# A two-layer attention kernel: five late sums split between ScalarE and GpSimd, and a head in a new order

### What does this kernel compute?

```python
def layer(x, emb, mask):                       # per layer, weights left out
    xn = layernorm(x)
    q = softmax(heads(xn @ Wq + bq), over features of a head)
    k = softmax(heads(xn @ Wk + bk, masked), over tokens)
    v = heads((xn @ Wv + bv) with masked tokens zero)
    y = q @ (k.T @ v)
    scale, shift = split(silu(emb) @ W_emb + b_emb)
    h = layernorm(y) * (1 + scale) + shift
    return x + silu(h) @ W_out + b_out
```

### What was edited?

In the head:
- TensorE begins with fourteen products of a tile of zeros into a bank not yet used; the bias product of the weight rows moves from behind the two weight products to the front, and the transposes of item 0 go ahead of the key weight rows.
- SyncE issues the loads of the masks, of sequence 2, of the bias rows, of the conditioning terms and of the indicators; those of the last three groups but the bias rows were ScalarE's. SyncE's loads of the key weights and of the query and value weights come behind them. ScalarE loads the table of exponentials after two sequences and the identity.
- All engines have a new order of `first_steps`. VectorE takes the statistics of item 0 ahead of the folded columns, and the offset of item 0 ahead of the statistics of item 1. It also fills the tile of zeros.

In the middle, `x_offset` stands earlier in VectorE's `step`.

In the tail, for items 25 to 29 VectorE's `residual` is replaced: ScalarE copies the bank, scaled, to one of three SBUF buffers (space of the first layer's raw weights), which frees the bank, and GpSimd adds the copy to the sequence. `film_shift` of items 28 and 29 goes from VectorE to GpSimd. The lists of `last_steps` are put in a new order. The core of the diff:

```diff
-    SCALE_ON_DVE, SHIFT_ON_DVE = LAST - 2, LAST - 4
+    SCALE_ON_DVE, SHIFT_ON_DVE = LAST - 2, LAST - 2
+    COPIED = range(LAST - 7, LAST - 2)
+    COPIES = 3
+        def out_copy(a):
+            return part(w_raw[0], (a.index - COPIED.start) % COPIES, N)
...
 # SyncE, first_steps
                 load_column_terms()
+                load_masks()
+                load_group(2)
+                load_bias_rows()
+                load_cond()
                 load_k_weights()
-                load_masks()
                 load_qv_weights()
                 store_mask_rows()
-                load_bias_rows()
                 mask_row(at(0))
+                load_indicators()
...
 # ScalarE
+            def copy_out(a):
+                j = a.index
+                act.wait_ge(o_done, j + 1)
+                if j - COPIES in COPIED:
+                    act.wait_ge(*summed(j - COPIES))
+                nc.scalar.activation(out_copy(a), out_bank(a), ACT.Copy, scale=1.0 / OUT_SCALE).then_inc(o_copied, 1)
...
 # ScalarE, first_steps
                 load_group(1)
-                load_group(2)
-                load_cond()
+                exp_table()
+                x_normalise(at(0))
+                load_group(3)
+                cond_half_tanh()
                 load_embedding(0, 0)
+                turned_z_high(at(0))
                 load_embedding(0, 1)
                 load_embedding(0, 2)
-                exp_table()
                 load_embedding(0, 3)
-                load_indicators()
-                x_normalise(at(0))
-                load_group(3)
...
 # GpSimd
+            def add_copied_out(a):
+                j = a.index
+                pool.wait_ge(o_copied, j - COPIED.start + 1)
+                pool.wait_ge(x_plus_ready, j + 1)
+                pool.tensor_tensor(sequence_of(a), sequence_of(a), out_copy(a), ALU.add).then_inc(x_late, 1)
...
 # VectorE, first_steps
-                fold_columns(0)
                 x_statistics(at(0))
                 x_aggregate(at(0))
                 x_variance(at(0))
+                x_offset(at(0))
                 x_statistics(at(1))
-                x_offset(at(0))
+                x_aggregate(at(1))
+                fold_columns(0)
+                x_variance(at(1))
                 mask_rows()
...
 # TensorE
+            def unused_products(n):
+                pe.wait_ge(unused_made, 1)
+                for _ in range(n):
+                    mm(ps_g[:, :], unused[:, 0:P], unused[:, :], start=True, stop=True)
+            def qv_bias_product():
+                pe.wait_ge(consts_made, 1)
+                pe.wait_ge(bias_in, 16)
+                mm(qv_weight_row, bias_ones[:, :], bias_row[:, :], start=True, stop=False)
...
 # TensorE, first_steps
+                unused_products(10)
+                unused_products(4)
+                qv_bias_product()
+                turn_z(at(0))
                 k_weight_rows(0)
-                turn_z(at(0))
                 qv_weight_rows(0)
```

More of the change, by code:

```diff
@@ L222, in varied, with out_read, summed @@
             return (x_ve_early, j + 1) if j < X_VAR_ON_DVE else (x_ve_ready, j - X_VAR_ON_DVE + 1)
+        def out_read(j):
+            if j in COPIED:
+                return (o_copied, j - COPIED.start + 1)
+            return (x_new, j + 1 if j < COPIED.start else j + 1 - len(COPIED))
+        def summed(j):
+            return (x_late, j - COPIED.start + 1) if j in COPIED else out_read(j)
+        def out_copy(a):
+            return part(w_raw[0], (a.index - COPIED.start) % COPIES, N)
         def z_read(j):
@@ L278, in load_masks, with load_cond, load_indicators, load_sequences @@
                 load(m1r[:, :], mask1_row, mask_in)
+            def load_cond():
+                load(cond[:, :], cond_t, cond_in)
+                load(m0c[:, :], mask0_col, cond_in)
+                load(m1c[:, :], mask1_col, cond_in)
+            def load_indicators():
+                load(head_ind[:, :], indicators, const_in)
+            def load_sequences(first, n, sem):
+                load(x_all[:, first * N:(first + n) * N].rearrange("p (a t f) -> p a t f", a=n, t=T),
+                     x_dram[:, first:first + n], sem)
+            def load_group(i):
+                load_sequences(*X_GROUPS[i], x_in[i])
             def load_bias_rows():
@@ L644, in first_steps @@
                 load_group(1)
-                load_group(2)
-                load_cond()
+                exp_table()
+                x_normalise(at(0))
+                load_group(3)
+                cond_half_tanh()
                 load_embedding(0, 0)
+                turned_z_high(at(0))
                 load_embedding(0, 1)
                 load_embedding(0, 2)
-                exp_table()
                 load_embedding(0, 3)
-                load_indicators()
-                x_normalise(at(0))
-                load_group(3)
                 load_group(4)
-                load_rows(1)
[L657 to L666, removed]
+                k_weights_high(0)
+                load_group(5)
+                load_in_weights(1)
+                x_normalise(at(1))
+                qv_weights_high(0)
+                turned_z_high(at(1))
+                load_group(6)
+                load_rows(1)
+                film_parts_copy(0)
+                load_group(7)
+                v_masked(at(0), 0)
                 exp_k(at(0))
+                v_masked(at(0), 1)
                 x_normalise(at(2))
-                film_parts_copy(0)
-                v_masked(at(0), 1)
-                v_masked(at(0), 0)
+                x_normalise(at(3))
                 exp_k_turned(at(0))
-                x_normalise(at(3))
-                load_embedding(1, 1)
-                load_group(7)
                 exp_k(at(1))
                 turned_z_high(at(2))
+                v_masked(at(1), 0)
                 exp_q(at(0))
+                v_masked(at(1), 1)
+                load_embedding(1, 0)
                 film_rows(0)
-                v_masked(at(1), 0)
-                v_masked(at(1), 1)
                 exp_q_turned(at(0))
@@ L684, in first_steps @@
                 x_normalise(at(4))
+                exp_q(at(1))
                 turned_z_high(at(3))
+                load_out_weights(0)
+                exp_k(at(2))
                 z_high(at(4))
-                exp_k(at(2))
-                exp_q(at(1))
-                load_out_weights(0)
+                load_embedding(1, 1)
+                v_masked(at(2), 1)
                 v_masked(at(2), 0)
-                v_masked(at(2), 1)
                 exp_q_turned(at(1))
@@ L695, in first_steps @@
                 exp_q(at(2))
+                out_weights_high(0)
                 exp_k_turned(at(2))
-                load_embedding(1, 2)
-                out_weights_high(0)
                 exp_q_turned(at(2))
                 v_masked(at(3), 0)
+                load_out_weights(1)
                 v_masked(at(3), 1)
+                load_embedding(1, 2)
+                exp_k(at(3))
                 x_normalise(at(6))
+                exp_q(at(3))
+                half_tanh(at(0))
                 x_normalise(at(7))
+                load_group(8)
                 z_high(at(6))
-                exp_k(at(3))
+                v_masked(at(4), 1)
                 v_masked(at(4), 0)
[L707 to L710, removed]
                 exp_k_turned(at(3))
                 g_high(at(0))
-                exp_q(at(3))
-                load_out_weights(1)
+                z_high(at(7))
                 exp_k(at(4))
                 exp_k(at(5))
-                load_group(8)
+                half_tanh(at(1))
                 exp_q_turned(at(3))
-                half_tanh(at(1))
                 exp_q(at(4))
+                exp_k_turned(at(4))
+                g_high(at(1))
                 v_masked(at(5), 0)
-                g_high(at(1))
-                exp_k_turned(at(4))
                 exp_q_turned(at(4))
+                x_normalise(at(8))
                 v_masked(at(5), 1)
-                x_normalise(at(8))
+                half_tanh(at(2))
                 z_high(at(8))
                 exp_q(at(5))
+                exp_k(at(6))
+                v_masked(at(6), 0)
                 exp_k_turned(at(5))
-                exp_k(at(6))
                 v_masked(at(6), 1)
-                half_tanh(at(2))
-                v_masked(at(6), 0)
                 exp_q_turned(at(5))
+                load_embedding(1, 3)
                 g_high(at(2))
                 x_normalise(at(9))
+                load_group(9)
+                exp_k_turned(at(6))
+                exp_k(at(7))
                 z_high(at(9))
-                exp_k_turned(at(6))
-                load_group(9)
-                exp_k(at(7))
                 v_masked(at(7), 0)
@@ L793, in last_steps @@
                 g_high(at(27))
+                exp_q(at(31))
                 half_tanh(at(28))
-                exp_q(at(31))
+                copy_out(at(25))
```

(127 more changed lines are left out.)

139 lines of the change are left out of this document (56 added, 83 removed).

### Where does the old version spend its time?

How to read it: one execution, slowest core, us unless ns; L and a number is a source line. 1 busy time by engine, 2 the same in 40 slices (tenths; PEclk the granted TensorE clock), 3 DMA queues, 4 the chain that set the end, 5 groups by cost and what they waited for, 6 DMA issues and landing times.

```text
span 282.6 us, 8947 instructions
## 1 busy us (share of the span) xinstructions
PE 263.6 (93%) x2772; PEld 189.7 (67%) x2772; DVE 264.9 (94%) x872; ACT 217.9 (77%) x497; POOL 217.1 (77%) x294
## 2 busy tenths in 40 slices
PE   3889999999999999999999999999999999999665
PEld 2346767666777577777777767777777777776543
DVE  3679999999999998999999999999999999999983
ACT  1557987886787789887799989999999999797320
POOL 1056589999999999999999888888988886694230
PEclk9999999999999999999999999999999999999979
DMA  6995358974956887566559764595575699977863
GB/s 221 372 336 145 80 129 163 187 124 100 183 115 130 133 132 111 95 132 78 132 124 127 146 119 115 109 154 115 133 119 122 138 164 156 157 166 173 177 187 113
DMA packets 84929, 41.77 MB, mean 148 GB/s; under 512 B 65617, under 2 KB 79121, under 8 KB 84882
## 3 DMA queue, kind: packets, MB, share of 16 engines
q1 hardware_dynamic: 77794, 33.07, 62.1%
q10 hardware_dynamic: 7088, 8.13, 9.4%
HBM read 21.68 MB, written 4.29 MB: 92 GB/s over the span
## 4 chain that ended last, share of the span: by engine, by line
POOL 32%; PE 32%; issue 17%; DVE 8%; DMA 7%; ACT 2%; POOLq 1%; ACTq 0%; DVEq 0%; SPq 0%
PE ps_qv L1777 11%; POOL y_z L892 7%; POOL h_half L240 6%; POOL x_all L923 5%; PE ps_k L1758 5%; POOL h L245 4%; POOL y_rstd L867 4%; PE ps_eo L1812 4%; PE ps_y L1904 4%; POOL x_rstd L858 3%; PE ps_eq L1857 2%; DMA m_row<-mask_rows 2%; DMA x_all<-in_x 2%; DMA mask_rows<-m_add 2%; PE ps_eo L1795 2%
## 5 line engine op out<-in xcount | busy, mean ns | idle before, releaser
L1777 PE MATMUL ps_qv<-w_hi,zt_hi 128*128 128x512 f16 x128 | 48.8, 381 | 0.6 <-DVE q_sub L1273 0.5
L1777 PE MATMUL ps_qv<-w_hi,zt_lo 128*128 128x512 f16 x128 | 48.5, 379 | 0.0
L1777 PE MATMUL ps_qv<-w_lo,zt_hi 128*128 128x512 f16 x128 | 48.5, 379 | 0.0
L923 POOL TENSOR_TENSOR x_all<-x_all,row_b 128x512 f32<-128x512 f32 x32 | 41.2, 1289 | 0.3 <-ACT z L522 0.2
L867 POOL TENSOR_TENSOR y_rstd<-y_ve,neg_half 128x2 f32<-128x2 f32 x32 | 22.5, 703 | 24.0 <-DVE y_ve L1357 24.0
L892 POOL TENSOR_SCALAR y_z<-y_n,y_neg,y_rstd 128x256 f32<-128x256 f32 x64 | 37.3, 591 | 2.9
L240 POOL TENSOR_TENSOR h_half<-y_z,film_ab 128x512 f32<-128x512 f32 x30 | 38.3, 1278 | 0.2
L858 POOL TENSOR_TENSOR x_rstd<-x_ve,neg_half 128x2 f32<-128x2 f32 x32 | 24.1, 753 | 17.7 <-DVE x_ve L235 15.8
L245 POOL TENSOR_TENSOR h<-h_half,film_ab 128x512 f32<-128x512 f32 x28 | 35.8, 1277 | 0.2
L1758 PE MATMUL ps_k<-zt_hi,w_hi 128*128 128x256 f16 x128 | 34.9, 273 | 0.7 <-DMA zt_hi<-z_hi 0.5
L563 ACT ACTIVATE ek<-k_neg,k_neg_max 128x256 f32<-128x256 f32 x64 | 31.9, 501 | 4.5 <-DVE k_neg_max L1228 4.1
(11 more groups left out here) (118 smaller groups left out, 696.9 us busy)
## 6 DMA issues: line engine op xcount, KB each, us to landing
film_ab<-film_rows SPq DMA_DIRECT2D x32, 256.0 KB, 3.5
m_row<-mask_rows SPq DMA_DIRECT2D x32, 128.0 KB, 3.7
out<-x_all SPq DMA_DIRECT2D x16, 256.0 KB, 3.1
x_all<-in_x ACTq DMA_DIRECT2D x6, 512.0 KB, 5.7
wemb<-in_w_emb ACTq DMA_DIRECT2D x8, 256.0 KB, 5.0
x_all<-in_x ACTq DMA_DIRECT2D x4, 256.0 KB, 5.2
w_raw<-in_w_in ACTq DMA_DIRECT2D x1, 768.0 KB, 5.6
w_raw<-in_w_in SPq DMA_DIRECT2D x1, 512.0 KB, 6.6
```

The source lines that it names most:

```text
L923: pool.tensor_tensor(by_token(sequence_of(a)), by_token(sequence_of(a)), row_b[a.layer][:, bo:bo + D].unsqueeze(1).to_broadcast([P, T, D]) ...
L1777: last = mm(part(ps_qv, t, BANK), zz[p][:, (t * C + c) * P:(t * C + c + 1) * P], w[l][:, c * W + D:(c + 1) * W], start=(n == 0), stop=(n = ...
```

### What were the times without the change?

| What | Value |
|---|---|
| Median of 3 runs | 283.47 us (282.56 to 283.53) |
| Profiled execution | 284.62 us, its span 282.6 us |
| TensorE matmul busy (PE) | 263.6 us, 93% of the span |
| VectorE busy (DVE) | 264.9 us, 94% |
| ScalarE busy (ACT) | 217.9 us, 77% |
| GpSimd busy (POOL) | 217.1 us, 77% |
| PE and DVE busy from 0 to 14 us | 8.06 and 7.16 us |
| PE and DVE busy from 160 to 200 us | 39.89 and 40.00 us |
| PE and DVE busy from 260 to 270 us | 7.25 and 9.96 us |

### Did it help?

The edit cost 2.6% of the run time.

The changed kernel took 291.01 us (median of 4 runs, 289.72 to 293.37) against 283.50 us before in the same session: a ratio of 1.0255 with a 95% interval of 1.0151 to 1.0358. The profiled execution took 289.72 us, its span is 287.9 us.

What follows compares the result with a forecast made beforehand. The prediction took TensorE and VectorE as nearly always busy between the ends, the mask chain as last in the head and VectorE as full in the tail: 283.5 - 1.7 - 2.3 = 279.5 us, range 276.5 to 282.5.

Steps and rivals of the forecast that it cites:

- Two ends are touched, and between them what an end gains stays gained.: Middle: TensorE and VectorE are nearly always busy between head and tail, so a gain at either end should persist.
- Head, minus 1.7 us.: Head: second sequence lands 1.5 to 2 us sooner, and the mask chain, which ends last, moves with it: minus 1.7 us.
- Tail, minus 2.3 us.: Tail: five residuals leave full VectorE, plus some film shifts, less a longer GpSimd shift: minus 2.3 us.
- beside the final products: Tail: GpSimd's sums come behind its last normalisation, beside the final products, and should not end last.
- Zeros, about nothing.: Head: fourteen products of zeros run while TensorE waits for loads until 4.93 us anyway: about nothing.
- The rival that was named, late key weights,: Head: key weights some 4 us later, weight chain passes mask chain; GpSimd eats tail gain; about 285 us; slower 0.09.

### Why was the prediction wrong?

The main cause of the slowdown is two changes of order that the prediction gave no term: of one short operation in VectorE's repeated step, and of all engines' first steps from item 2 on. It is not the loads or the tail, which the prediction costed. The changed kernel took 291.0 us, a ratio to the kernel before of 1.0255. With the short operation, the offset (`x_offset`), put back in its old place in the repeated step, the changed kernel took 287.0 us (ratio 1.0097); with the order of the first steps put back from item 2 on, and the early offset kept, 287.4 us (1.0114). With both put back it took 285.2 us (1.0042), 5.8 us less than the 291.0.

- **"Two ends are touched, and between them what an end gains stays gained."** This step failed first. The diff also moves the offset ahead of the gate and the q maximum in VectorE's repeated step, and the prediction put that at nothing. In the first layer its input comes from GpSimd, which has itself just waited for a reciprocal of VectorE. With 1.4 us less work in front of it VectorE stands 0.60 us per item, and items take 7.92 us instead of 7.61. The kernel before with this one line moved took 286.5 us, ratio 1.0073 (1.0039 to 1.0107): its trace loses 4.1 us from item 6 to item 16 and wins 1.4 us back in the second layer, where this wait does not occur. So a fully busy middle does not guard a gain: the order inside a step is part of why it is fully busy.
- **Head, minus 1.7 us.** Forecast was that the second sequence lands 1.5 to 2 us sooner and the chain that builds, stores and reloads the key mask moves with it. The sequence landed 0.8 us sooner (6.03 against 6.84 us), but the mask rows, behind more entries of the new list, began at 7.76 us against 7.57, the mask row landed at 18.60 against 18.59, and VectorE's first operation on the keys of the first item began at 18.75 against 18.73. The term was mis-sized: it measured zero in this trace, and a loss in the four other traced kernels with the new head (19.5 to 20.0 us, against 18.7 to 19.3 in the four with the old one).
- **The new order of items 3 to 9** had no term at all. The changed kernel was 3.1 us ahead at item 2 and 2.7 us behind at item 6. From item 3 to item 6 it took 22.8 us, with or without the zeros; with the old order put back 19.3 us, as in the kernel before. VectorE's folding of the second layer's columns there began under GpSimd sums and took 1.29 and 1.31 us instead of 0.28 and 0.22; with the old order of these items it took 0.28 and 0.22. The Trainium skill's page "SBUF — State Buffer", section "Who interferes with whom", says that VectorE in a two-port mode, or with two SBUF inputs while GpSimd reads SBUF, contends with GpSimd for shared ports, and that whichever issues first has them for the whole instruction and blocks the other. The trace agrees: GpSimd's sums began first (35.78 and 37.04 us, the folding 35.88 and 37.08), and the folding ended 0.1 us after them, at 37.17 and 38.39 us; in which mode it ran no row shows. That these collisions are the whole cost of the order is argued and not shown: the stretched time from item 2 to item 7 was 6.5 us, against 3.5 before and 3.5 with the old order put back, but that order was put back on all engines at once.
- **Tail, minus 2.3 us.** The five sums did leave VectorE, but the tail alone on the kernel before measured 283.8 us, ratio 1.0007 (0.9969 to 1.0045). The step that failed is that GpSimd's sums run "beside the final products" at no cost: three of them, 4.61 us, begin together with the last two film operations of VectorE and stretch these from 0.69 and 0.68 to 1.74 and 1.15 us, at the end, where little is left to hide it. GpSimd had room in its busy share, not at that moment.
- **Zeros, about nothing.** Alone they gave 283.2 us, ratio 0.9983 (0.9944 to 1.0021), so this held there. What they cost in the changed kernel is not shown: without them it took 289.6 us, ratio 1.0178 (1.0121 to 1.0235) against 1.0255 (1.0151 to 1.0358).
- **The rival that was named, late key weights,** was in part right about the chain and was not the main cause. The weights did come 3.9 us later to TensorE (8.82 against 4.93 us), but the first key projection began at 14.06 us against 14.23, since the bias product and the transposes of the first item were no longer in front of it and the four query and value products took 2.39 instead of 3.50 us. VectorE then worked without a stop up to 18.75 us, when the mask row had just landed (18.60 us). Without the zeros this list of work, and not the mask row (18.17 us), set the first key operation, at 20.01 us.

Left open: with offset and late order both put back the kernel still took 0.42% more than before (0.04 to 0.80), 1.2 us. In its trace the key shifts of items 3 to 28 lie within about half a microsecond of those before, and the clock is at half from 269.6 to 276.4 us, in the tail, 3.4 us longer than before. Nor do the two causes add up exactly: 4.0 and 3.6 us undone one by one, 5.8 together. The clock is a rival for such remainders. With both put back the runs at a lower mean granted clock are the slower ones: 283.9 to 284.9 us at 0.986 to 0.994 and 284.9 to 287.1 us at 0.975 to 0.982. The changed kernel's four runs were all at 0.977 to 0.982, while the kernel before was at 0.993 or more in 28 of 31 runs beside the experiments. At like clock (0.975 to 0.982) undoing both still takes off 5.0 us (291.0 against a median of 286.0 us), so the two orders stay the main cause; which part of the change lowers the clock was not tried.

### What carries over to other kernels?

In a static list of an engine that is full, look for every operation that moves towards its producer, however short, and count the work that stood in between: 0.15 us of work moved past 1.4 us of cover cost 0.3 us in each step of the first layer, where its producer was late, and won 0.1 us in each of the second. Read the progress of one milestone through the whole kernel before explaining anything by an engine's busy share; it gives the place of a loss in one table. And when work goes to an engine that is "free", look for what the other engines do in the very microseconds in which it will run.

### What did the hardware show that was not expected?

- With fourteen products of zeros on TensorE from 1.2 us on, the granted clock fell to 1.2 GHz later, for 3 to 7 us at a time in the head or the middle, in four of the five traced kernels that had them (from 9 and from 115 us in the changed kernel, from 15 us with the zeros alone), and in none of the four without them before 272 us. What in the fifth kept it up was not asked.
- In the first 5 us the view of the granted clock reads 1.00 whether or not TensorE has worked, but the first key weight products took 2.04 us for 4 without the zeros (before) and 1.03 us where the zeros alone stood in front of them. The trace of the kernel before holds no record of the clock up to 13.0 us, and the view shows 1.00 where there is none. That these products took twice as long is seen in the durations alone.
- The same kernel was slower in runs with a lower mean granted clock: with offset and late order put back 283.9 to 284.9 us in four runs at 0.986 to 0.994, and 284.9 to 287.1 us in six at 0.975 to 0.982. That the clock is the cause was not tested, and the kernel with the tail alone shows no such order.
- A blocked VectorE operation appears as a long one, not as idle time: 1.29 us for 0.28 us of work, ending 0.1 us after the GpSimd operation that began before it.
